# Stacked score operands filled straight from SBUF, 24 transfers a group, in place of a round trip through DRAM

## The edit

Each product of parts is now filled by its own copy from SBUF to SBUF: one transfer takes 64 partitions of one part (1 KB each) and lays them into 8 rows of a stack (8 KB each). That is 6 products x 2 row halves x 2 operands = 24 transfers of 64 KB a group. The channels are laid out with the row half slowest, so that a half is 64 neighbouring partitions; the host orders weights, biases and the rotary table to match. The DRAM scratch and its writes are gone. One semaphore per stack becomes three, and GpSimd may overwrite the parts only once the transfers that read them have landed.

```diff
-RUNS = ((0, 0, 3), (0, 1, 2), (0, 2, 1))
+TERMS = ((0, 0), (1, 1), (2, 2), (0, 1), (1, 2), (0, 2))
+N_READS = 2 * len(TERMS)
...
-            def rows(scratch, dst, side, done):
-                src = scratch.rearrange("s (d r j) t -> (s d) r (j t)", d=DH, r=2)
-                to = dst[:].rearrange("r j t -> r (j t)")
-                for r in range(2):
-                    row = KS * r + 1
-                    for run in RUNS:
-                        first, n = run[side], DH * run[2]
-                        sp.dma_start(to[row:row + n, :], src[DH * first:DH * first + n, r, :]).then_inc(done, 16)
-                        row += n
+            def rows(parts, dst, side, done):
+                for at, term in enumerate(TERMS):
+                    for r in range(2):
+                        row = KS * r + 1 + DH * at
+                        sp.dma_start(dst[row:row + DH, :, :], parts[KS * r:KS * (r + 1), term[side], :]).then_inc(done, 16)
...
             for u in range(NG):
                 p = u % 2
-                qs, ks = m.q_scratch[p], m.k_scratch[p]
-                if u > 1:
-                    sp.wait_ge(stack[p], 16 * n_reads * (u // 2))
-                sp.wait_ge(s.q_split, u + 1)
-                sp.dma_start(qs.rearrange("s p t -> p s t"), q_parts[:]).then_inc(s.q_out, 16)
-                if u == 0:
-                    sp.wait_ge(s.k_split, 1)
-                    sp.dma_start(ks.rearrange("s p t -> p s t"), k_parts[:]).then_inc(s.k_out, 16)
                 if u > 1:
                     sp.wait_ge(s.t_mm, 2 * G * (u - 1))
                     masks(u)
-                sp.wait_ge(s.q_out, 16 * (u + 1))
-                rows(qs, q_stack[p], 0, stack[p])
-                if u > 0:
-                    sp.wait_ge(s.k_split, u + 1)
-                    sp.dma_start(ks.rearrange("s p t -> p s t"), k_parts[:]).then_inc(s.k_out, 16)
-                sp.wait_ge(s.k_out, 16 * (u + 1))
-                rows(ks, k_stack[p], 1, stack[p])
+                sp.wait_ge(s.q_split, u + 1)
+                rows(q_parts, q_stack[p], 0, q_in[p])
+                sp.wait_ge(s.k_split, u + 1)
+                rows(k_parts, k_stack[p], 1, k_in[p])
...
                 if u > 0:
-                    pool.wait_ge(out_sem, 16 * u)
+                    pool.wait_ge(read[(u - 1) % 2], 16 * N_READS * ((u - 1) // 2 + 1))
                 nc.gpsimd.tensor_copy(parts[:, at[0], :], value[:]).then_inc(s.split, 1)
...
                 if b == 0 and half == 0:
-                    pe.wait_ge(stack[p], 16 * n_reads * (n // G // 2 + 1))
+                    loads = n // G // 2 + 1
+                    pe.wait_ge(mask_in[p], 32 * loads)
+                    pe.wait_ge(q_in[p], 16 * N_READS * loads)
+                    pe.wait_ge(k_in[p], 16 * N_READS * loads)
...
     def by_width(v):
-        return v.reshape(*v.shape[:-1], H, DH).swapaxes(-1, -2).reshape(v.shape)
+        return v.reshape(*v.shape[:-1], 2, HJ, DH).swapaxes(-1, -2).reshape(v.shape)
```

More of the change, by code:

```diff
@@ L37 @@
 K_AT = (2, 1, 0)
-RUNS = ((0, 0, 3), (0, 1, 2), (0, 2, 1))
+TERMS = ((0, 0), (1, 1), (2, 2), (0, 1), (1, 2), (0, 2))
 KS = 64
+N_READS = 2 * len(TERMS)
 HJ = H // 2
-assert 1 + DH * sum(n for _, _, n in RUNS) <= KS
+assert 1 + DH * len(TERMS) <= KS
 MASKED = float(2 ** 100)
@@ L360, in attention8 @@
                  "split", "split0", "full0", "rotary_in", "q_swap_mm", "k_swap_mm", "q_turn", "k_turn", "full", "q_split", "k_split",
-                 "q_out", "k_out", "stack0", "stack1", "v_mm", "v",
+                 "mask_in0", "mask_in1", "q_in0", "q_in1", "k_in0", "k_in1", "v_mm", "v",
                  "s_mm", "s_free", "top_mm", "top_t", "t_mm", "t_free",
                  "o_mm", "recip", "o_free", "out_mm", "biased", "x", "bn", "stats")
-        stack = s.stack0, s.stack1
-        n_reads = 4 * len(RUNS) + 2
+        mask_in, q_in, k_in = (s.mask_in0, s.mask_in1), (s.q_in0, s.q_in1), (s.k_in0, s.k_in1)
         half_rows = (slice(0, KS), slice(KS, 2 * KS))
@@ L376, in masks @@
                     sp.dma_start(k_stack[u % 2][KS * r:KS * r + 1, :, :],
-                                 mask.unsqueeze(1).to_broadcast([1, HJ, G * T])).then_inc(stack[u % 2], 16)
-            def rows(scratch, dst, side, done):
-                src = scratch.rearrange("s (d r j) t -> (s d) r (j t)", d=DH, r=2)
-                to = dst[:].rearrange("r j t -> r (j t)")
-                for r in range(2):
-                    row = KS * r + 1
-                    for run in RUNS:
-                        first, n = run[side], DH * run[2]
-                        sp.dma_start(to[row:row + n, :], src[DH * first:DH * first + n, r, :]).then_inc(done, 16)
-                        row += n
+                                 mask.unsqueeze(1).to_broadcast([1, HJ, G * T])).then_inc(mask_in[u % 2], 16)
+            def rows(parts, dst, side, done):
[3 more added lines that the diff above has]
+                        sp.dma_start(dst[row:row + DH, :, :], parts[KS * r:KS * (r + 1), term[side], :]).then_inc(done, 16)
             for u in range(2):
@@ L414, in _, with split @@
             done = 0
-            def split(u, value, parts, at, value_sem, turn, turn_sem, out_sem, done_sem):
+            def split(u, value, parts, at, value_sem, turn, turn_sem, read, done_sem):
                 nonlocal done
@@ L436, in _ @@
             q_term, k_term = (q_turn, k_turn) if rotate else (None, None)
-            split(0, qf, q_parts, Q_AT, s.qf, q_term, s.q_turn, s.q_out, s.q_split)
+            split(0, qf, q_parts, Q_AT, s.qf, q_term, s.q_turn, q_in, s.q_split)
             for u in range(1, NG):
-                split(u, qf, q_parts, Q_AT, s.qf, q_term, s.q_turn, s.q_out, s.q_split)
-                split(u, kf, k_parts, K_AT, s.kf, k_term, s.k_turn, s.k_out, s.k_split)
+                split(u, qf, q_parts, Q_AT, s.qf, q_term, s.q_turn, q_in, s.q_split)
+                split(u, kf, k_parts, K_AT, s.kf, k_term, s.k_turn, k_in, s.k_split)
                 pool.wait_ge(s.xn, G * u)
@@ L1898, in program @@
         m.masked_scratch = nc.dram_tensor("masked_scratch", (NB, 2), F32, kind="Internal").ap()
-        m.q_scratch, m.k_scratch = (
-            [nc.dram_tensor(f"{n}_scratch{i}", (PARTS, 128, G * T), BF16, kind="Internal").ap() for i in range(2)]
-            for n in "qk")
         m.loads = sems(ctx, nc, "program", "spread", "gates", "w1", "w2", "w3")
@@ L1942, in by_width @@
     def by_width(v):
-        return v.reshape(*v.shape[:-1], H, DH).swapaxes(-1, -2).reshape(v.shape)
+        return v.reshape(*v.shape[:-1], 2, HJ, DH).swapaxes(-1, -2).reshape(v.shape)
     def swap(v):
-        return v.reshape(*v.shape[:-1], DH // 2, 2, H)[..., ::-1, :].reshape(v.shape)
+        return v.reshape(*v.shape[:-1], DH, 2, HJ)[..., ::-1, :].reshape(v.shape)
     pairs = DH // 2
@@ L1955 @@
     cos, sin = np.cos(angle)[:, None, :] * np.ones_like(sign), np.sin(angle)[:, None, :] * sign
-    rotary = np.concatenate([np.repeat(c.reshape(DH, T), H, axis=0) for c in (cos, sin)], axis=1)
+    rotary = np.concatenate([np.tile(np.repeat(c.reshape(DH, T), HJ, axis=0), (2, 1)) for c in (cos, sin)], axis=1)
     wm, bm = p("l3_W_mod"), p("l3_b_mod")
```

## What the kernel has to compute

```python
# layer 0 (layer 1 has no rotary turn, another norm, and a mask with blocked keys)
q = split_heads(h @ wq + bq)              # [32, 16, 128, 8]
k = split_heads(h @ wk + bk)
v = split_heads(h @ wv + bv)
q, k = apply_rotary(q, sin, cos), apply_rotary(k, sin, cos)
scores = einsum('bhqd,bhkd->bhqk', q, k) / sqrt(8)
attn = softmax(where(mask, scores, -inf))
out = einsum('bhqk,bhkd->bhqd', attn, v)
x = x + out @ wo + bo
```

## Baseline

| what | value |
|---|---|
| median of three runs | 1355.46 us |
| the profiled execution's own time | 1355.46 us |
| its span | 1353.7 us |
| mean granted TensorE clock | 0.976 of full speed |
| TensorE matmul busy | 1183.3 us (87%) |
| VectorE busy | 790.0 us (58%) |
| GpSimd busy | 286.3 us (21%) |
| q1, the queue of these transfers | 40880 packets, 71.17 MB, 21.2% of 16 DMA engines |

### One profiled run, no edit

How to read it: one execution, slowest core, us unless ns; L and a number is a source line. 1 busy time by engine, 2 the same in 40 slices (tenths; PEclk the granted TensorE clock), 3 DMA queues, 4 the chain that set the end, 5 groups by cost and what they waited for, 6 DMA issues and landing times. The chain is left out here.

```text
span 1353.7 us, 35138 instructions
## 1 busy us (share of the span) xinstructions
PE 1183.3 (87%) x13914; PEld 818.9 (60%) x13914; DVE 790.0 (58%) x1575; ACT 631.7 (47%) x1081; POOL 286.3 (21%) x307
## 2 busy tenths in 40 slices
PE   5699898798789888799886689999999999999698
PEld 2356656566356666456675456666676666666466
DVE  6578888633267778545487645555555556555322
ACT  2144443353354544343377555455544545553163
POOL 6435432010334250011364300000000000000131
PEclk9899999999799999999999899999999999998899
DMA  7543443000444442000100201111111111111101
GB/s 260 120 95 88 102 101 74 2 1 0 108 95 96 109 108 62 1 1 0 63 2 1 124 17 36 41 34 31 31 39 39 31 31 31 40 37 32 32 24 39
DMA packets 41472, 73.72 MB, mean 54 GB/s; under 512 B 8144, under 2 KB 29072, under 8 KB 37776
## 3 DMA queue, kind: packets, MB, share of 16 engines
q1 hardware_dynamic: 40880, 71.17, 21.2%
q10 hardware_dynamic: 480, 0.96, 0.2%
HBM read 40.59 MB, written 14.73 MB: 41 GB/s over the span
## 5 line engine op out<-in xcount | busy, mean ns | idle before, releaser
L569 DVE TENSOR_REDUCE top<-att_s_ps 128x8 f32<-128x1024 f32 x128 | 156.2, 1220 | 66.9 <-PE att_s_ps L706 66.9
L1732 PE MATMUL att_m_ps<-att_ht,w 128*128 128x256 f32 x512 | 121.0, 390 | 13.1 <-ACT att_ht L1567 13.1
L489 ACT ACTIVATE att_probs<-att_t_ps,all_masked_cols 128x1024 f32<-128x1024 f32 x64 | 71.3, 1115 | 114.3 <-PE att_t_ps L733 114.3
L487 ACT ACTIVATE att_probs<-att_t_ps,all_masked_cols 128x1024 f32<-128x1024 f32 x64 | 71.3, 1115 | 104.8 <-PE att_t_ps L733 104.8
L1732 PEld LDWEIGHTS att_m_ps<-att_ht,w 128*128 128x128 f32 x512 | 89.3, 189 | 36.8 <-ACT att_ht L1567 14.2
L1590 ACT ACTIVATE att_probs<-att_t_ps 128x512 f32<-128x512 f32 x128 | 71.4, 599 | 85.0 <-PE att_t_ps L1776 85.0
L1651 DVE RECIPROCAL att_recip<-att_sum_ps 128x512 f32<-128x512 f32 x32 | 107.3, 3353 | 3.8 <-PE att_sum_ps L1800 1.7
L1574 ACT COPY att_qk<-att_m_ps 128x512 f32<-128x512 f32 x128 | 75.0, 586 | 68.6 <-PE att_m_ps L1732 68.6
L1772 PEld LDWEIGHTS att_t_ps<-att_qk 64*128 64x128 f32 x1024 | 78.8, 189 | 45.5 <-issue 29.6
L1550 POOL TENSOR_TENSOR tokens<-tokens,att_gated_bias 128x256 f32 (+1 forms) x16 | 11.7, 729 | 407.4 <-DVE att_xn L303 407.4
L1772 PE MATMUL att_t_ps<-att_qk 64*128 64x128 f32 x1024 | 96.5, 307 | 0.4 <-DVE att_top_t L1635 0.4
(11 more groups left out here) (247 smaller groups left out, 2348.8 us busy)
## 6 DMA issues: line engine op xcount, KB each, us to landing
att_spread<-att_recip SPq DMA_DIRECT2D x256, 64.0 KB, 2.0
q_scratch<-att_q_parts SPq DMA_DIRECT2D x16, 384.0 KB, 3.2
k_scratch<-att_k_parts SPq DMA_DIRECT2D x16, 384.0 KB, 6.1
q_stack<-q_scratch SPq DMA_DIRECT2D x32, 192.0 KB
k_stack<-k_scratch SPq DMA_DIRECT2D x32, 192.0 KB
q_stack<-q_scratch SPq DMA_DIRECT2D x32, 128.0 KB
k_stack<-k_scratch SPq DMA_DIRECT2D x32, 128.0 KB
gates_l<-gate_scratch SPq DMA_DIRECT2D x1, 4096.0 KB, 12.0
```

Source lines behind the costliest of these rows:

```text
L569: nc.vector.tensor_reduce(top[n % 2][:].rearrange("p (r k) -> p r k", r=2)[:, :, QUAD * half:QUAD * (half + 1)], s_ps[:].rearrange("p (r h ...
L1732: last = nc.tensor.matmul(m_ps[i % 2][:, C * k:C * (k + 1)], m.w3[:, at:at + 128], ht[:], start=True, stop=True)
```

## A guess before measuring

TensorE and VectorE set the pace, and the new fill, 26 us, overruns its 21.4 us window: about 32 us in later groups plus 8 us twice make 48 us, about 1403 us; predicted 1400 us, between 1354 and 1470.

## On the chip

The edit cost 0.99% of the run time.

The kernel after takes 1369.08 us (median of four runs, 1367.42 to 1371.72), before it was 1355.55 us (median of four): a ratio of 1.0099, with a 95% interval of 1.0081 to 1.0118. It is 13.5 us slower.

What follows compares the result with a forecast made beforehand.

Steps and rivals of the forecast that it cites:

- What bounds the stage: Where the change acts: TensorE and VectorE set the pace, fills run beside; TensorE waits only at a layer's start, 0.35 us.
- Few destination rows keep few engines busy: New fill, 8 rows at a time: read from the old tail's 66 GB/s at DMA share 0.43, against 138 GB/s before.
- the old fill's tail: End of a fill before the change, only the last short runs left: 66 GB/s at a DMA share of 0.43.
- The rate of 1.0 us for 64 KB: New fill's transfers at the old tail's rate: 24 take 24 us, a fill 26 us with masks and start.
- 0.35 us each hides beneath: Issue of the new fill's 24 transfers, 0.35 us each, claimed hidden beneath their 24 us of transfer time.
- the sum: Both layers: about 32 us for later groups' fills plus 8 us twice for first fills, 48 us, so about 1403 us.
- The 0.7 us that the sum allowed a fill to start: New fill: 0.7 us to start, beside 1.3 us for masks and 24 us for transfers, within its 26 us.
- The strongest way to the other side: New fill at 138 GB/s or better takes 13 us: 1354 us, or 1352; chances 0.22 within 0.2%, 0.05 faster.

## Review

### Why the prediction had the direction right and the size wrong

The main cause of the measured 13.5 us: TensorE waits for the stacks. Its matmuls stood 12.9 us for the copies in the profiled execution, against 1.0 us before, and the span grew by 12.8. A first fill took 19.4 us, from 42.9 to 62.3 us of the span, and TensorE started 3.3 us later than before. Two limits of nearly the same size lie behind that. Copies into 8 neighbouring rows drained at 95 GB/s; and one queue handed out the 24 copies at 0.64 us each. With the rows of a product 6 apart the kernel took 1362.5 us; with the keys handed out by GpSimd's queue 1364.9 us; with both 1354.6 us, a ratio to the kernel before of 1.0002 (0.9992 to 1.0011). Neither alone gives the whole loss back, and together they do, so both are needed to explain it. GpSimd's queue also moves larger packets, but the first fill shows the same with ScalarE's as the second queue, whose packets are as small as those of SyncE's: in a stretch of 4 us the rate went from 96 to 97 GB/s with the rows side by side, and from 108 to 155 with the rows apart.

**What bounds the stage.** The prediction said that TensorE waits for a fill only at a layer's start, so that removing the trip through DRAM saves next to nothing and only a longer fill can move the time. That held: those waits were 1.0 us in all, and with every wait for a copy gone the time was that of the kernel before.

**Few destination rows keep few engines busy.** The prediction read this from the old fill's tail, and it held. With the old reads from DRAM merely cut into runs of 8 rows the kernel took 1392.5 us, its first reads took 18.0 us in place of 14.1, and while nothing else was moving the DMA share was 0.49 to 0.52. The Trainium skill's page "DMA: Bandwidth & Descriptors", section "Why a DMA increments its semaphore by 16 and not by 1", says that a transfer issued by hardware runs on the largest number of engines, up to 16, that divides the size of the slowest dimension on both sides; for 8 rows that is 8. The trace agrees: a share of 0.50 is 8 of 16 engines. But few engines alone don't make the copies slow. With the rows apart and ScalarE's queue for the first keys, the copies still went to 8 rows each, at a share of 0.51; they came at 155 GB/s, above the 138 of an old fill, and TensorE's first scores in layer 0 stood for no copy. So it was in part luck that the prediction had the direction right: the loss came from two things that it didn't have, the neighbouring rows and the time of the issue.

The first of them: the rows also were neighbours. A 1 KB packet held its engine about 98 ns in the changed kernel and about 60 ns with the rows 6 apart. The Trainium skill's page "SBUF — State Buffer", section "Door 1: The DMA port swizzle", says that four neighbouring partitions share one of 16 ports and that a port carries 27.2 GB/s. The runs agree in direction, since only the distance of the rows was changed; no run shows a single port's rate by itself.

**The rate of 1.0 us for 64 KB: the step that failed.** The prediction took the rate from 1.5 us at the tail of an old fill, 66 GB/s, and had a fill of 26 us with its masks, 24.7 without. The first fill took 19.4 us. The sustained rate of such copies was 95 to 98 GB/s, or 0.67 to 0.69 us for 64 KB, and the old reads cut to 8 rows came at 98 to 105 GB/s while they moved alone. So a short tail isn't a rate; why that one showed so little wasn't tried.

**The issue "0.35 us each hides beneath": wrong too.** This is the second of the two things. That figure came from reads from DRAM. A copy within SBUF took 0.64 us to hand out, so 24 take 15.5 us and are a limit of their own: with the rows apart the first keys landed 1.9 us after the last issue. The two misses have opposite signs, and the size of the first covers the second.

**Where the sum went wrong.** The prediction charged 8 us for each of the two first fills, and 32 us for twelve later fills that would miss by 4.6 us a window of 21.4 us, from a stack coming free to its next scores. The first fills cost 3.7 and 4.0 us of waiting, 6.7 us more than before together. Most later fills met their window, as the third group's in layer 0 did: all five waits behind the layer starts come to 5.2 us. So 44.5 us were forecast and 13.5 came. A cost behind a window is steep: a first fill forecast about a quarter too long (24.7 against 19.4) went with a later groups' share six times too large (32 against 5.2). The 0.7 us that the sum allowed a fill to start stood on no row; even with the rows apart the first keys landed 1.9 us after the last issue.

**The strongest way to the other side** had the packets pipeline at 138 GB/s or better and the time at 1354 us. It came about only when both limits were lifted in all groups, at 182 GB/s in the first fill and 1354.6 us; and even then the 0.2% to be won at best didn't show.

### What to carry to other kernels

Before a round trip through DRAM is replaced by many small copies, count three things for one buffer's fill: issues times the issue time of that very form on its queue, bytes over the rate that the few destination rows allow, and the window in which a fill costs nothing. Take a rate from the middle of a transfer and not from its tail. If the order of the rows is free, lay the rows of one copy apart, and if the issue then sets the pace, share it between two queues that are both idle at the time: ScalarE's, which came late at layer 1's start, gained nothing there.

### What the runs showed of the hardware that was not expected

- The time to hand out a transfer depends on its form: 0.64 us each for twelve copies within SBUF of 8 x 8 x 512, 0.34 us each for twelve reads of 8 rows of 8 KB from DRAM, the same 64 KB into the same rows. A source in DRAM alone doesn't make it short, as the old kernel's two mask reads from DRAM took 1.28 us, 0.64 each, and packets of 1 KB alone don't make it long, as its write of `q_parts` to DRAM took 0.38 us. Which property does it wasn't tried.
- Rows of a stack 6 partitions apart in place of side by side took the packet from about 98 to 60 ns and the kernel from 1369.1 to 1362.5 us, with no other edit.
- A higher DMA share isn't a higher rate. With the keys from GpSimd's queue and rows side by side the share was 0.95 at 106 GB/s in a stretch of the first fill; with the rows 6 apart it was 0.69 at 182 GB/s.
